# Half of the head prepared beside the steps, one row of 24 long matmuls in each step, and a stored mask read by DVE

### Which function is being tuned?

```python
# x: (32, 128, 2048) f32, one adapter and one session per batch row
Bx  = einsum('bni,bri->bnr', x, B[adapter])              # rank 16
t   = einsum('bnr,bor->bno', Bx, A[adapter])
t   = t[:, perm] split in 16 heads of 128
t   = gelu(einsum('bhd,hdm->bhm', t, up))                # m = 512
x   = x + (einsum('bhm,hmd->bhd', t, down))[:, unperm]
xm  = x * (arange(128) < chan_len)                        # per batch row
h   = gelu(einsum('bct,bch->bht', xm, W_sess[session]) + b_sess[session])
y   = (einsum('bht,hs->bst', h, W2) + b2) * (arange(2048) < seq_len)
out = x + einsum('bsk,nk->bsn', y, dequantized(qweight)) + bias
```

### What was edited?

The head prepares 8 of the 16 heads (`EARLY = 8`) and one group of Bx (`AHEAD = 1`). The chunks of the other seven groups go to the end of the first 28 steps and write to the bank DN (by turns with YP in the head); the tables of the other 8 heads are made in the second quarter, one matmul each fourth step, with the splitting on POOL. In each step both up products come first, then both turns, then the down product and the mixer's two products with nothing between. DVE masks y straight from PSUM, with b2 added in the same instruction, by 0/1 masks of 8 bits that the head makes once, stores, and that SyncE loads for every iteration of four steps. The split of `w_sess` moves into step 1, and the parts of Bx are stored once instead of twice; the loads make the copies.

```diff
-AHEAD = 2
+AHEAD = 1
+EARLY = 8
+LATE = H - EARLY
...
 def stage0_order(chunk, select, weights):
-    pairs = {2: (0, 1), 3: (2,), 4: (3, 4), 5: (5, 6), 6: (7,)}
-    for n in range(AHEAD * HQ):
-        chunk(n // HQ, n % HQ)
-        for pair in pairs.get(n, ()):
-            weights(pair)
-        if select and n % HQ == HQ - 1:
-            select(n // HQ)
+    chunk(0, 0)
+    weights(0)
+    chunk(0, 1)
+    weights(1)
+    chunk(0, 2)
+    chunk(0, 3)
+    if select:
+        select(0)
+    for pair in range(2, EARLY // 2):
+        weights(pair)
...
 # TensorE, a step
                     wait(pe, s_gl, 2 * s)
                     hidden(i, k, 0)
+                    if earlier(i, k, 7):
+                        pe.wait_ge(s_gl1, s - 6)
+                    hidden(i, k, 1)
                 if tx:
...
                     mm.then_inc(s_tx, 1)
+                if now and ty:
+                    turn_y()
                 if dn:
                     down_half(0)
-                if now:
-                    if earlier(i, k, 7):
-                        pe.wait_ge(s_gl1, s - 6)
-                    hidden(i, k, 1)
-                if group is not None:
-                    if ty:
-                        wait(pe, s_ye, UNROLL * ty[0] + ty[1] + CREDIT)
-                    bx_chunk(group, k % HQ, (k // HQ + AHEAD) % 2)
+                if m1:
+                    mixer_hidden()
                 if dn:
                     down_half(1)
...
+                if m2:
+                    mixer_out()
+                if chunks or late is not None:
+                    if dn:
+                        pe.wait_ge(s_x1, UNROLL * dn[0] + dn[1] + 1)
+                    for g, c in chunks:
+                        bx_chunk(g, c, chunk_parity(k))
+                if late is not None:
+                    turn = k // HQ
+                    pe.wait_ge(s_lup[turn], 16 * (i - LAST // NQ + 1))
+                    pe.wait_ge(s_lar[turn], 16 * (i - LAST // NQ + 1))
+                    nc.tensor.matmul(DN, larow[:, turn, :], lup[:, turn, :], start=True, stop=True).then_inc(s_lg, 1)
...
 # ScalarE, a step
-                    nc.scalar.activation(yb[:], YP, ACT.Identity, bias=b2_sb[:, 0:1]).then_inc(s_yb, 1)
...
 # VectorE, a step
-                    dve.wait_ge(s_yb, v3 + 1)
+                    dve.wait_ge(s_mk[par], 16 * (ym_item[0] + 1))
+                    dve.wait_ge(s_m2, v3 + 1 + CREDIT)
                     wait(dve, s_ty, v3)
-                    v.scalar_tensor_tensor(ym[:], permrow_f[:, bass.ds(ym_item[0] // (NG // 2) * HQ * P, HQ * P)],
-                                           time_f[:, bass.ds(b, 1)], yb[:], ALU.is_lt, ALU.mult,
+                    v.scalar_tensor_tensor(ym[:], YP, b2_sb[:, 0:1], mask[:, par, ym_item[1] % GB, :], ALU.add, ALU.mult,
                                            accum_out=ysum[:, bass.ds(v3, 1)]).then_inc(s_ym, 1)
```

More of the change, by code:

```diff
@@ L80, in earlier, with chunks_of, chunk_parity, late_of @@
     return i2, k2
+def chunks_of(i, k):
+    if isinstance(i, int) and i == 0 and k < 2:
+        return [(1, 2 * k), (1, 2 * k + 1)]
+    g, c = (2 * i + 1, k + 2) if k < 2 else (2 * i + 2, k - 2) if k < 6 else (2 * i + 3, k - 6)
+    return [] if isinstance(i, int) and g >= NG else [(g, c)]
+def chunk_parity(k):
+    return 0 if 2 <= k < 6 else 1
 def step_loop(engine, body, tail):
-    for k in range(UNROLL):
-        body(0, k, k // HQ + AHEAD)
-    with engine.Fori(1, (NG - AHEAD) // 2) as i:
+    quarter = LAST // NQ
+    def late_of(i, k):
+        return 2 * i + (k // HQ - 2 * quarter) if k % HQ == 1 else None
+    def first_quarter(i):
         for k in range(UNROLL):
-            body(i, k, 2 * i + (k // HQ + AHEAD))
-    with engine.Fori((NG - AHEAD) // 2, LAST) as i:
+            if k:
+                behind = chunks_of(i, k - 1)
+            else:
+                behind = [] if isinstance(i, int) and i == 0 else chunks_of(i - 1, UNROLL - 1)
+            body(i, k, chunks_of(i, k), None, behind, None)
+    first_quarter(0)
+    with engine.Fori(1, quarter - 1) as i:
+        first_quarter(i)
+    first_quarter(quarter - 1)
+    with engine.Fori(quarter, 2 * quarter) as i:
         for k in range(UNROLL):
-            body(i, k, None)
+            body(i, k, [], late_of(i, k), [], late_of(i, k - 1) if k else None)
+    with engine.Fori(2 * quarter, LAST) as i:
+        for k in range(UNROLL):
+            body(i, k, [], None, [], None)
     for k in range(tail):
-        body(LAST, k, None)
+        body(LAST, k, [], None, [], None)
 def stage0_order(chunk, select, weights):
-    pairs = {2: (0, 1), 3: (2,), 4: (3, 4), 5: (5, 6), 6: (7,)}
-    for n in range(AHEAD * HQ):
-        chunk(n // HQ, n % HQ)
-        for pair in pairs.get(n, ()):
-            weights(pair)
-        if select and n % HQ == HQ - 1:
-            select(n // HQ)
+    chunk(0, 0)
[8 more added lines that the diff above has]
+        weights(pair)
 def wait(engine, sem, count):
@@ L149, in build @@
         x_idx = sb(st01, "x_idx", [P, NIT, HQ], I32)
-        w_idx = sb(st01, "w_idx", [P, NIT, GB], I32)
+        w_idx = sb(st01, "w_idx", [P, NG, GB], I32)
         ad_v = sb(st01, "ad_v", [P, NIT + 1, GB], I32)
-        time_f = sb(st01, "time_f", [P, B], F32)
-        permrow_f = sb(st01, "permrow_f", [P, D], F16)
+        mask = sb(st01, "time_mask", [P, 2, GB, HQ * P], I8)
         bias_v = sb(st01, "bias_v", [P, 2, B], F32)
@@ L170, in build @@
         s_bpk = [sem(f"b_picked{n}") for n in range(2)]
-        s_apg = sem("a_rows_loaded")
+        s_apg = [sem(f"a_rows_loaded{n}") for n in range(2)]
+        s_pri = sem("perm_row_loaded")
+        s_wraw = sem("w_loaded")
+        s_whi = sem("w_high")
+        s_lup = [sem(f"late_up_loaded{n}") for n in range(2)]
+        s_lar = [sem(f"late_a_rows_loaded{n}") for n in range(2)]
+        s_lg = sem("late_g_product")
+        s_lge = sem("late_g_copied")
+        s_lgm = sem("late_g_middle")
+        s_lgs = sem("late_g_split")
+        s_lgst = sem("late_g_stored")
         s_acol = sem("a_tiles_picked")
@@ L278, in build @@
         s_m2 = sem("y_product")
-        s_yb = sem("y_bias_added")
+        s_mst = sem("masks_stored")
+        s_mk = [sem(f"mask_loaded{n}") for n in range(2)]
+        s_mm = sem("masks_made")
         s_ym = sem("y_mask_applied")
@@ L303, in build @@
         st2.close()
-        y_raw = [raw_a[:, n, :] for n in range(6)] + [raw_b[:, n, :] for n in range(2)]
+        y_raw = [raw_a[:, n, :] for n in range(5)] + [raw_b[:, n, :] for n in range(3)]
         s_ph2 = sem("stage1_done")
@@ L329, in build, with chunk_bank, mixer_operand @@
         s_os = [sem(f"out_stored{n}") for n in range(4)]
+        def chunk_bank(g, c):
+            return YP if isinstance(g, int) and g <= AHEAD and c % 2 else DN
+        def mixer_operand(k, now):
+            return (mh, ml) if now or k % 2 == 0 else (ah[:, 0, 0, :, :], al[:, 0, 0, :, :])
         block = top.enter_context(nc.Block())
-        SMALL = 16 * 10
+        SMALL = 16 * 7
         def valid(x, first, last):
@@ L381, in wait_slot_used, with store_bx @@
                 eng.wait_ge(s_acc, NB * PRODUCTS * (pr + before) + NB * (p + 1))
[L383 to L391, removed]
+        def store_bx(eng, g, stored):
+            for x in range(3):
+                eng.dma_start(bx_dram[g, x, :, :].rearrange("r (b t) -> b r t", b=GB), bxp[:, x, :]).then_inc(stored, 16)
         def wait_stage1_stores(eng):
@@ L429, in load_down @@
                              down[:, q * HQ * MT * P:(q + 1) * HQ * MT * P]).then_inc(s_draw, 16)
[L431 to L438, removed]
+            load_chunk(0, 0)
+            load_up(0)
+            load_up(1)
+            for c in range(1, HQ):
+                load_chunk(0, c)
+            load_down(0, draw0)
+            for n in range(2, EARLY // 2):
+                load_up(n)
             def load_bx(g, par, free, stored):
@@ L446, in load_bx @@
                 wait(sp, s_u, free)
-                sp.dma_start(bxw[:, par, :],
-                             bx_dram[bass.ds(g, 1), :, :].rearrange("o p m -> (o p) m")).then_inc(s_bld1[par], 16)
-            for q in range(NQ):
[L451 to L473, removed]
-                if q == 0:
[L475 to L489, removed]
@@ new lines, in load_bx, with load_g @@
+                for copy in range(2):
+                    sp.dma_start(bxw[copy * 3 * R:(copy + 1) * 3 * R, par, :],
+                                 bx_dram[bass.ds(g, 1), :, 0:R, :].rearrange("o x r t -> (o x) r t")).then_inc(s_bld1[par], 16)
+                sp.dma_start(bxw[6 * R:KG, par, :],
+                             bx_dram[bass.ds(g, 1), 0, 0:R, :].rearrange("o r t -> (o r) t")).then_inc(s_bld1[par], 16)
+            def load_g(h):
+                if h < EARLY:
+                    sp.wait_ge(s_gst[h // 2 % 2], 48 * (h // 4 + 1))
+                else:
+                    sp.wait_ge(s_lgst, 16 * (h - EARLY + 1))
+                for part in range(2):
```

(266 more changed lines are left out.)

185 lines of the change are left out of this document (70 added, 115 removed).

### What does the profiler show before the change?

One profiled execution on the slowest core, in us unless ns is written; L12 is line 12 of the kernel. 1 busy time (PEld: TensorE's weight loads), 2 busy tenths in 40 slices (PEclk: granted clock), 3 DMA queues, 4 the chain that ended last, 5 costly groups with the idle time before them and its releaser, 6 DMA issues. The chain is left out here.

```text
span 2026.3 us, 37800 instructions
## 1 busy us (share of the span) xinstructions
PE 1857.7 (92%) x10784; PEld 1481.1 (73%) x10785; DVE 1440.1 (71%) x2064; ACT 1357.8 (67%) x1835; POOL 761.9 (38%) x813
## 2 busy tenths in 40 slices
PE   2458878999999999999999979999999999999996
PEld 1146656778888788877888758777888788878885
DVE  3445555788888888888888767988377836783677
ACT  1145556888888888888888745656565656566654
POOL 4227654575555656465546257201010100010001
PEclk9779999999999999999999989999999999999998
DMA  7976665674457545485445388768466845774675
GB/s 242 329 221 208 206 209 180 170 197 140 138 171 203 151 151 155 151 216 160 131 140 181 97 290 293 224 206 294 125 191 223 274 131 185 235 257 147 188 234 193
DMA packets 228985, 397.12 MB, mean 196 GB/s; under 512 B 26497, under 2 KB 104705, under 8 KB 226306
## 3 DMA queue, kind: packets, MB, share of 16 engines
q1 hardware_dynamic: 102000, 198.38, 32.1%
q0 software_dynamic: 48384, 152.87, 22.9%
q10 hardware_dynamic: 78482, 44.48, 7.6%
HBM read 285.52 MB, written 110.12 MB: 195 GB/s over the span
## 5 line engine op out<-in xcount | busy, mean ns | idle before, releaser
L932 PE MATMUL psum<-yh,qf 128*128 128x512 f32 x1792 | 701.0, 391 | 20.7 <-DVE yl L1409 12.4
L934 PE MATMUL psum<-yl,qf 128*128 128x512 f32 x1792 | 698.6, 390 | 0.0
L932 PEld LDWEIGHTS psum<-yh,qf 128*128 128x128 f32 x1792 | 337.2, 188 | 98.9 <-issue 13.8
L934 PEld LDWEIGHTS psum<-yl,qf 128*128 128x128 f32 x1792 | 337.2, 188 | 68.7
L814 PE MATMUL psum<-act_h,dwt 128*128 128x512 f32 x1024 | 345.3, 418 | 3.1 <-DVE act_l L1291 3.1
L1291 DVE TENSOR_TENSOR act_l<-act_raw,act_h 128x1024 fp32r<-128x1024 f32 x256 | 317.8, 1241 | 25.3 <-ACT act_raw L1001 25.3
L720 POOL DMA_DIRECT2D out<-out_rows x128 | 69.2, 540 | 667.1 <-DVE out_rows L1454 656.6
L1104 ACT ACTIVATE qf<-qi 128x1024 fp32r<-128x1024 int8 x160 | 171.5, 1072 | 179.5 <-PE psum L934 144.9
L999 ACT ACTIVATE act_h<-psum 128x1024 fp32r<-128x1024 f32 x256 | 265.0, 1035 | 17.6 <-PE psum L793 17.4
L1001 ACT ACTIVATE act_raw<-psum 128x1024 f32<-128x1024 f32 x256 | 266.8, 1042 | 0.0
L1306 DVE SCALAR_TENSOR_TENSOR y_masked<-permrow_f,time_f,y_biased 128x512 f32<-128x512 f32 (+1 forms) x128 | 98.7, 771 | 211.0 <-ACT y_biased L1045 211.0
(11 more groups left out here) (108 smaller groups left out, 2869.8 us busy)
## 6 DMA issues: line engine op xcount, KB each, us to landing
y_raw_a<-y_rows SPq DMA_DIRECT2D x288, 256.0 KB, 4.4
xch<-xT SPq DMA_DIRECT2D x64, 512.0 KB, 4.9
x1r<-x_rows SPq DMA_DIRECT2D x128, 256.0 KB, 4.8
out<-out_rows POOLq DMA_DIRECT2D x128, 256.0 KB, 4.4
y_rows<-y_turned ACTq DMA_DIRECT2D x120, 256.0 KB, 2.6
y_raw_b<-y_rows SPq DMA_DIRECT2D x96, 256.0 KB, 4.7
gw<-g_parts SPq DMA_DIRECT2D x48, 256.0 KB, 4.6
g_parts<-gpart ACTq DMA_DIRECT2D x24, 256.0 KB, 4.7
```

Of the source, the lines that this page charges most:

```text
L932: nc.tensor.matmul(psum[:, n, :], qf[:, x % QF, n * P:(n + 1) * P], yh[:, x % 4, :], start=first_mm, stop=False, skip_group_check=True)
L934: mm = nc.tensor.matmul(psum[:, n, :], qf[:, x % QF, n * P:(n + 1) * P], yl[:, x % 4, :], start=False, stop=kk == HK - 1, skip_group_check ...
```

### What were the times without the change?

| | before |
|---|---|
| time, median of 3 | 2028.86 us (2027.76 to 2036.33) |
| the profiled execution's own time | 2028.25 us |
| its span | 2026.3 us |
| PE busy | 1857.7 us, 92% |
| DVE busy | 1440.1 us, 71% |
| ACT busy | 1357.8 us, 67% |
| POOL busy | 761.9 us, 38% |
| mean granted clock of PE | 0.975 |

### Did it help?

The edit cost 6.0% of the run time.

The kernel became slower: 2151.64 us median (2144.34 to 2156.62, 4 runs) against 2028.46 us (2027.76 to 2036.33), a ratio of 1.0595 (95% interval 1.0553 to 1.0637). The profiled execution of after took 2154.1 us, with a span of 2152.4 us and a mean granted clock of 0.937 (before: 0.975).

The account below looks back on a forecast made before the run. The prediction took TensorE's matmuls to bound the filled part of stage 1, and TensorE's waiting the head. Its terms, 2029 - 25 - 45 - 20 + 12, gave about 1950 us; it predicted 1948 us, between 1905 and 1998 us.

Parts of the forecast that it names:

- The head: 45 us less, from the first up product: In the head, with four pairs and half the chunks, the first up product comes at about 73 us, 45 us less.
- 20 us of waits less: In the first quarter, moving the chunk to the step's end removes most of y's 17.0 us wait and some behind it.
- 12 us of added work: Four more chunk steps and eight late matmuls, at the end of a step where nothing hides them, add about 12 us.
- The row of 24 long matmuls: In about 104 filled steps, one row instead of three saves two starts, 0.24 us a step, 25 us in all.
- DVE's mask being late for the turn of y: If DVE's mask is late by 1 us in each of 128 steps, 128 us return; time about 2050 us.

### Why was the prediction wrong?

The prediction was faster, 1948 us, within 1905 to 1998 us; measured were 2151.64 us, slower by 123 us.

**The main cause was not among its terms.** It counted TensorE's work and its waits, and put the loads of the head tables at nothing, without a reason, although the change rewrote them so that three copies are the outermost dimension of the transfer. With that rewriting alone in the kernel before, the time rose from 2028.95 to 2150.24 us (ratio 1.0615). With the rows outermost and the copies inside, in these loads and in those of Bx, the changed kernel took 2011.39 us (ratio 0.9903); it is called the mended kernel below. With plain transfers of 16 rows for the tables alone it took 2033.34 us. So the order of dimensions costs 121 us in the one kernel and 140 us in the other, at least 118 of these 140 by the tables, and is the whole of the measured slowdown.

The path is this. The loads run on three of the 16 DMA engines (shares of 0.19 to 0.20 and 68 to 81 GB/s, against 234 to 263 GB/s with the order turned round). At the start of a quarter 96 of the 512 packets of a store of the turned y, 3 of every 16, are held up there; ACT cannot reuse its one buffer (110.3 us of waiting, 9.2 us before); TensorE cannot reuse the bank that ACT would empty (89.7 us, 12.0 us in the mended kernel). In the head TensorE waits for the loads themselves and for the x behind them: by the starts of the up products, 45 of the 144 us between the two kernels' spans arise before step 8 (counted from 0).

**The head: 45 us less, from the first up product.** It came 37.7 us earlier in the changed kernel, and 54.9 us earlier (62.78 against 117.64 us) in the mended one, so the start of the first step was sized well enough. The failing step was to take this lead as a gain. Step 8 began at 174.61 us before and at 158.55 us in the mended kernel: of 55 us 16 were left, as the first eight steps took 96 us instead of 57. In them the mended kernel waited 19.7 us for chunks of x that the head had taken in before, and 12.2 us for the bank that a chunk now writes to, to be emptied by DVE. In the changed kernel as measured, step 8 began at 203.39 us, and the lead had become a lag. The timelines of PE, of before, the mended and the changed kernel in turn:

```profile
174.61 0.62 PE L793 MATMUL psum<-bxw,gw 112*128 112x128 bf16 x8
...
158.55 2.29 PE L907 MATMUL psum<-bxw,gw 112*128 112x128 bf16 x16 [2.90 <-DMA bxw<-bx_parts]
...
203.39 2.29 PE L907 MATMUL psum<-bxw,gw 112*128 112x128 bf16 x16 [4.64 <-DMA bxw<-bx_parts]
```

**The first quarter: 20 us of waits less, 12 us of added work.** The wait for the chunk's sum (17.0 us) did go. In the mended kernel the 24 steps from step 8 to step 32 took 236 us against 245, 8 us less, which is the net of the two terms. It does not show that each was right: the late matmuls come after step 32, and part of the added chunk work was paid in the first eight steps. The changed kernel took 267 us for the same steps.

**The row of 24 long matmuls: 0.24 us for each step, 25 us in all.** The long matmuls did shrink from 1.48 + 2.84 + 1.47 = 5.79 us to 5.58 us, 0.21 us less. But the turn of x took 0.44 us where it had taken 0.37, and both up products 0.90 us for 0.89, so a step fell only from 7.41 (713.54 - 706.13, in the timeline of PE of before) to 7.28 us, 0.13 us:

```profile
713.54 0.62 PE L793 MATMUL psum<-bxw,gw 112*128 112x128 bf16 x8
```

The mechanism was right; the term had to be taken from the whole step, not from the row. Nor did it come out as a gain: from step 32 to the last step's start the mended kernel took 721 us and the kernel before 711, with the late matmuls and 12.0 us of waits for the stores of y against the shorter step. So a lead of 24 us at step 32 was 15 us at the start of the last step.

**The way to slower that was named, DVE's mask being late for the turn of y, did not come.** The mask started at 809.16 us and took 0.75 us, and the turn began at 810.21 us; TensorE waited 4.4 us for it in the whole run. Its price was also added up wrongly: 1950 and 128 us make 2078 us, not 2050.

With the cause taken away the kernel gains 1.0% (0.6 to 1.3%), not the 4% of the prediction, and 2011 us too lies above the range: the head's lead and the row of long matmuls were overcounted even without the loads.

### What carries over to other kernels?

Read the outermost dimension of every transfer that a change rewrites: three copies outside of 16 rows and 16 rows outside of three copies move the same bytes, and here they differed by 140 us in 2152. A DMA share that sits near n/16 while all wait for DMA is a sign of this fault; a low share alone is none, as the kernel before had 0.27 from 600 to 606 us with TensorE busy throughout. And count a lead won at the start at the point where the work that was moved is done too.

### What did the runs show of the hardware that was not expected?

Here a stall cost more than its length. After the wait of 9.80 us below, the row of 24 long matmuls took 728.95 - 721.04 = 7.91 us, where it takes 5.58 us in a step without a wait. The granted clock had fallen to 0.50, the lower of the two levels (1.2 GHz), when TensorE had stood idle, and came back while the row ran. Timeline of PE of the changed kernel, 703 to 743 us:

```profile
709.87 0.63 PE L998 MATMUL psum<-ident_sb,xt 128*128 128x128 f32 x4
720.30 1.09 PE L943 MATMUL psum<-ident_sb,y_masked 128*128 128x128 f32 x4 [9.80 <-ACT y_turned L1129]
721.04 1.20 PE L932 MATMUL psum<-act_h,dwt 128*128 128x512 f32 x2
...
728.95 1.07 PE L907 MATMUL psum<-bxw,gw 112*128 112x128 bf16 x16
```

The first two long matmuls are 1.20 us here, and 0.71 us in an undisturbed step. The stretches of the same time (window and its length; busy us of PE, PEld, DVE, ACT, POOL; granted clock; DMA share; GB/s):

```profile
712.00:718.00 6.00, 0.00 (x0) 0.00 (x0) 0.00 (x0) 0.00 (x0) 4.05 (x5) 0.53 0.60 176
718.00:724.00 6.00, 3.70 (x11) 3.15 (x12) 0.96 (x1) 3.54 (x5) 4.54 (x5) 0.50 0.79 215
724.00:730.00 6.00, 6.00 (x36) 4.78 (x36) 3.60 (x7) 2.59 (x4) 4.62 (x4) 0.83 0.50 169
```

The slow transfers also held up a store from another engine's queue that has nothing to do with them: ACT waited up to 14.6 us for a store of y to land while SyncE's loads ran. The store did not stand behind the whole of a load. From 706 to 712 us 49 packets of 512 bytes of ACT's queue started and 48 of 8192 bytes of SyncE's, so in number the two took about equal turns; but a small packet takes 0.03 us (median) and a large one 0.31 us.
